# Attention rounds in the order transposes, scores, values, with VectorE's copy of the values behind two row maxima

## What was changed

On TensorE each round goes transposes, scores, values instead of values, transposes, scores; the waits that stood ahead of the values stand ahead of what now comes first, or of the scores, and the transposes wait for the copy of those before them (`pT_ready`). On VectorE the copy of the values moves behind the two row maxima of its round.

```diff
@@ -869,23 +869,24 @@
                         dve.wait_ge(xbias_ready, a.stage * NG + g + 1)
                         add_y(a.stage, g * GB + i, 1)
 
-                    evacuate_out(a, n, 0)
                     inverse_sum(Q + 5, 5)
                     if isinstance(b, FeedForward):
                         normalise_rows(b.stage, 1, 0)
                     row_max(Q + 6, 6, a.keys)
                     row_max(Q + 7, 7, a.keys)
+                    evacuate_out(a, n, 0)
                     qk(1)
                     qk(2)
                     if isinstance(b, FeedForward):
                         take_hT(b.stage, 1, 1, y_ps)
                     inverse_sum(Q + 6, 6)
 
-                    evacuate_out(a, n + 1, 1)
                     inverse_sum(Q + 7, 7)
                     if on:
                         row_max(Q + 8, 8, b.keys)
                         row_max(Q + 9, 9, b.keys)
+                    evacuate_out(a, n + 1, 1)
+                    if on:
                         qk(4)
                         qk(5)
                         if last_pair and not last and isinstance(nxt, FeedForward):
@@ -896,10 +897,10 @@
                             context_rest(two_ahead[1], par, (nxt if last_pair else a).turn * NG + two_ahead[1])
                         inverse_sum(Q + 8, 8)
 
-                        evacuate_out(a, n + 2, 2)
                         inverse_sum(Q + 9, 9)
                         row_max(Q + 10, 10, b.keys)
                         row_max(Q + 11, 11, b.keys)
+                        evacuate_out(a, n + 2, 2)
                         if two_ahead is not None:
                             normalise_rows(two_ahead[0], two_ahead[1], two_ahead[2])
                         update(0)
@@ -908,12 +909,12 @@
                         moments_of_new(a.stage, g * GB, 1, False)
                         inverse_sum(Q + 10, 10)
 
-                        evacuate_out(a, n + 3, 3)
                         inverse_sum(Q + 11, 11)
                         row_max(Q + 12, 12, b.keys)
+                        row_max(Q + 13, 13, b.keys)
+                        evacuate_out(a, n + 3, 3)
                         if two_ahead is not None:
                             shape_hT(two_ahead[0], two_ahead[1], y_ps)
-                        row_max(Q + 13, 13, b.keys)
                         v(3, o_ps)
                         if two_ahead is not None:
                             split_hT(two_ahead[0], two_ahead[1], par)
@@ -1054,6 +1055,7 @@
             def transpose_probs(Q, q, keys):
 
 
+                at_least(pe, pT_ready, Q)
                 hold(pe, probs_ready, Q + 2, pe_held)
                 for odd in range(2):
                     for h in range(4):
@@ -1151,10 +1153,10 @@
                             pe.wait_ge(v_ready, v_after + (0, 1, 2, 2)[i])
                             project_v(b, 1 - par, i, bank)
 
+                    transpose_probs(Q + 2, 2, a.keys)
+                    scores(a, n + 3, 3, par)
                     pe.wait_ge(v_ready, v_after)
                     weigh_values(a, n, 0, par)
-                    transpose_probs(Q + 2, 2, a.keys)
-                    scores(a, n + 3, 3, par)
                     pe.wait_ge(hT_ready, a.stage * NG + g + 2)
                     if last:
                         pe.wait_ge(w_split, (nxt.number + 1) * W_PARTS)
@@ -1166,11 +1168,11 @@
                     pe.wait_ge(act_qk_ready, act_before + b.qk_count(0))
                     qk(3)
 
-                    pe.wait_ge(dve_qk_ready, dve_before + b.qk_count(2))
-                    weigh_values(a, n + 1, 2, par)
                     transpose_probs(Q + 4, 4, a.keys)
                     pe.wait_ge(act_qk_ready, act_before + b.qk_count(3))
+                    pe.wait_ge(dve_qk_ready, dve_before + b.qk_count(2))
                     scores(b, n + 4, 4, 1 - par)
+                    weigh_values(a, n + 1, 2, par)
                     if not b.thin:
                         qk(4)
                         pe.wait_ge(outT_ready, n + 3)
@@ -1180,18 +1182,18 @@
                         qk(7)
                         pe.wait_ge(dve_qk_ready, dve_before + b.qk_count(5))
 
-                    weigh_values(a, n + 2, 4, par)
                     transpose_probs(Q + 6, 6, a.keys)
                     pe.wait_ge(act_qk_ready, act_before + len(ACT_CHUNKS))
                     pe.wait_ge(dve_qk_ready, dve_before + len(DVE_CHUNKS))
                     scores(b, n + 5, 5, 1 - par)
+                    weigh_values(a, n + 2, 4, par)
                     v(0, qk_ps)
                     project_out(a, g * GB, n + 2, 0)
                     v(1, qk_ps)
 
-                    weigh_values(a, n + 3, 6, par)
                     transpose_probs(Q + 8, 8, b.keys)
                     scores(b, n + 6, 6, 1 - par)
+                    weigh_values(a, n + 3, 6, par)
                     pe.wait_ge(y_taken, y_before + 2)
                     if not last_pair:
                         transpose_rows(a.stage, g + 2, y_ps)
```

## What the kernel has to compute

```python
def _mha(q, k, v):
    attn = jax.nn.softmax(jnp.einsum('bhqd,bhkd->bhqk', q, k) * SCALE, axis=-1)
    out = jnp.einsum('bhqk,bhkd->bhqd', attn, v)
    b, h, n, d = out.shape
    return out.transpose(0, 2, 1, 3).reshape(b, n, h * d)
for i in range(DEPTH):
    h = _ln(x, ln1_g[i], ln1_b[i])
    ...
    x = _mha(_heads(q), _heads(k), _heads(v)) @ w_sa_o[i] + b_sa_o[i] + x
    ...
```

## The kernel as it stood

| what | value |
|---|---|
| time, median of 3 runs (lowest to highest) | 2960.59 us (2957.71 to 2963.56) |
| profiled execution, its time / its span | 2962.79 us / 2961.0 us |
| granted TensorE clock, mean | 0.991 |
| busy: TensorE, ScalarE, VectorE, GpSimd | 95%, 73%, 69%, 45% |
| chain that ended last: TensorE, VectorE, issue, ScalarE | 84%, 8%, 4%, 3% |
| L780 row maximum (VectorE), x896, mean | 668 ns |
| L805 copy of the values (VectorE), x448, mean | 682 ns |
| L561 copy of the transposes (ScalarE), x448, mean | 1030 ns |
| L435 product with the reciprocal (GpSimd), x896, mean | 1014 ns |

### Its profile

One profiled execution on the slowest core, in us unless ns is written; L12 is line 12 of the kernel. 1 busy time (PEld: TensorE's weight loads), 2 busy tenths in 40 slices (PEclk: granted clock), 3 DMA queues, 4 the chain that ended last, 5 costly groups with the idle time before them and its releaser, 6 DMA issues.

```text
span 2961.0 us, 97196 instructions
## 1 busy us (share of the span) xinstructions
PE 2825.3 (95%) x33408; PEld 2528.0 (85%) x33408; DVE 2047.8 (69%) x5244; ACT 2171.4 (73%) x8512; POOL 1331.7 (45%) x1480
## 2 busy tenths in 40 slices
PE   6999998989999999999999999999899999999998
PEld 5888887777788888888888888888888888888888
DVE  5677766676776777666777766777666766767775
ACT  4777767868867777667777667777577776677775
POOL 3444455535534444454444344444344443444332
PEclk9999999998999999999999999999999999999999
DMA  4000000000000000000000000000000000000000
GB/s 109 1 4 3 0 1 12 0 11 27 18 19 1 22 9 0 26 9 1 22 9 17 9 10 0 30 1 18 17 1 22 9 0 20 15 0 1 2 0 16
DMA packets 39469, 36.42 MB, mean 12 GB/s; under 512 B 13008, under 2 KB 33744, under 8 KB 39088
## 3 DMA queue, kind: packets, MB, share of 16 engines
q1 hardware_dynamic: 39216, 33.14, 4.1%
HBM read 32.09 MB, written 1.05 MB: 11 GB/s over the span
## 4 chain that ended last, share of the span: by engine, by line
PE 84%; DVE 8%; issue 4%; ACT 3%; DVEq 1%; DMA 0%; POOL 0%; ACTq 0%; SPq 0%
PE o_ps L1073 14%; PE score_ps L1048 14%; PE y_ps L1086 12%; PE pT_both L1062 9%; PE qk_ps L1017 5%; PE qk_ps L1019 4%; PE qk_ps L1018 4%; PE y_ps L1017 3%; DVE qkT L790 3%; PE o_ps L1019 2%; PE y_ps L1018 2%; PE o_ps L1017 2%; PE y_ps L1019 2%; PE o_ps L1018 2%; PE y_ps L1281 2%
## 5 line engine op out<-in xcount | busy, mean ns | idle before, releaser
L435 POOL TENSOR_TENSOR probs<-probs,rinv 128x480 f32<-128x480 f32 (+1 forms) x896 | 901.0, 1014 | 1208.3 <-DVE rinv L785 1207.4
L552 ACT ACTIVATE probs<-score_ps,negmax 128x128 f32<-128x128 f32 (+1 forms) x3584 | 1248.0, 375 | 112.4 <-DVE negmax L780 112.4
L552 ACT ACTIVATION_READ_ACCUMULATOR probs<-score_ps,negmax 128x1 f32 x3584 | 787.0, 220 | 0.0
L780 DVE TENSOR_REDUCE negmax<-score_ps 128x4 f32<-128x480 f32 (+1 forms) x896 | 569.7, 668 | 225.8 <-PE score_ps L1048 223.2
L561 ACT ACTIVATE pT<-pT_both 128x1024 f32<-128x1024 f32 (+1 forms) x448 | 461.6, 1030 | 224.0 <-PE pT_both L1062 216.6
L1073 PE MATMUL o_ps<-pT,v_sb 120*64 120x128 f32 (+3 forms) x7168 | 490.4, 279 | 44.6 <-DVE qkT L790 25.4
L1048 PE MATMUL score_ps<-qkT 64*128 64x120 f32 (+3 forms) x7168 | 505.8, 281 | 18.7 <-ACT probs L552 16.0
L1073 PEld LDWEIGHTS o_ps<-pT,v_sb 120*64 120x64 f32 (+3 forms) x7168 | 382.6, 133 | 132.0 <-issue 89.2
L1048 PEld LDWEIGHTS score_ps<-qkT 64*128 64x128 f32 (+1 forms) x7168 | 442.2, 190 | 29.4 <-ACT probs L552 13.1
L1086 PEld LDWEIGHTS y_ps<-wo_sb,outT 128*128 128x128 f32 x3328 | 405.7, 192 | 35.9 <-issue 15.9
L805 DVE COPY outT<-o_ps 128x512 f32<-128x512 f32 (+1 forms) x448 | 305.7, 682 | 168.5 <-PE o_ps L1073 147.6
(11 more groups left out here) (139 smaller groups left out, 5066.1 us busy)
## 6 DMA issues: line engine op xcount, KB each, us to landing
w_raw<-L_xattn_w_qkv SPq DMA_DIRECT2D x12, 512.0 KB, 4.8
w_raw<-L_xattn_w_kv SPq DMA_DIRECT2D x8, 384.0 KB, 5.2
wo_sb<-L_xattn_w_sa_o SPq DMA_DIRECT2D x8, 256.0 KB
w_raw<-L_xattn_w_q SPq DMA_DIRECT2D x4, 512.0 KB, 3.7
wo_sb<-L_xattn_w_ca_o SPq DMA_DIRECT2D x8, 256.0 KB
obias<-out_biases SPq DMA_DIRECT2D x1, 1408.0 KB, 12.0
w_raw<-L_xattn_Wq SPq DMA_DIRECT2D x2, 512.0 KB, 4.3
wo_sb<-L_xattn_Wo SPq DMA_DIRECT2D x4, 256.0 KB
```

Source lines behind the costliest of these rows:

```text
L435: nc.gpsimd.tensor_tensor(p, p, r, ALU.mult).then_inc(probs_ready, 1)
L552: e = nc.scalar.activation(probs[:, q % 4, h, 0:keys], score_bank(q)[:, h, 0:keys], ACT.Exp, bias=negmax[:, q % 4, h:h + 1], accum_out=sum ...
L780: nc.vector.tensor_reduce(negmax[:, q % 4, :], score_bank(q)[:, :, 0:keys], AX.X, ALU.max, negate=True).then_inc(negmax_ready, 1)
```

## On the chip

Slower: a run takes 4.4% more time than it did.

The change made the kernel slower: 3092.98 us (median of 4 runs, 3089.59 to 3094.28) against 2959.68 us before, a ratio of 1.0445 with a 95% interval of 1.0432 to 1.0459. That is 133 us more, where 3034 us (74 us more) was forecast, with a range that ended at 3064. The profiled execution took 3089.59 us, its span is 3087.8 us, 126.8 us longer than the span before; the granted clock is the same (0.990 against 0.991).

A forecast was written before the change was run, and what follows sets the result against it. The prediction took TensorE to bound the kernel (busy 95% of the span). New waits of 93 us, less two credits of 10 us, added 73 us to 2960.6 us, giving 3034 us, range 2980 to 3064.

The forecast's parts named there:

- TensorE bounds, so each new wait adds in full: Whole kernel: TensorE is busy 95% of the span and 84% of the chain, so any new wait adds in full.
- Round 1's scores wait for ScalarE's chunk 3 as long as the values did for VectorE's chunk 2, so nothing is won or lost: Round 1: hiding VectorE's copy of qkT (25.4 us) is offset by scores waiting about 0.25 us for chunk 3.
- Round 2's scores wait 0.33 us for VectorE's chunk 7: Round 2: transposes end before VectorE's copy of chunk 7 lets scores start, a new wait of 0.33 us a group.
- Round 1's chunk 5 waits 0.55 us for the copy of the values: Round 1: chunk 5 writes o_ps, but VectorE copies the values only after two maxima; a wait of 0.55 us.
- Round 3's fourth value projection waits 0.15 us: Round 3: VectorE's copy of the values holds the fourth value projection by 0.15 us.
- 90 groups, 93 us: 90 groups followed by a group with eight chunks, each losing 0.33 + 0.55 + 0.15 us: 93 us.
- Less 20 us for small waits and for groups where VectorE runs ahead: Credit against the losses: 10 us for small waits on pT and v_sb, 10 us for groups where VectorE runs ahead.
- Thin attentions were left out: The sum counted only 90 groups followed by a group with eight chunks, with no term for thin attentions.
- The rival, that VectorE gets ahead and no copy is late (2935 us): VectorE, relieved of a copy ahead of the maxima, gets ahead; 25.4 us are won: 2935 us. Chance of faster 0.09.

## Afterwards

### Why the prediction named the right side and a size too small

The main cause of the 133 us is TensorE's new order, with the scores ahead of the values. The scores now follow right behind the chunks of q and k that they read, and the values stand right ahead of the chunk that overwrites their bank; both now meet a copy that is not done. With the transposes still first, but the values back ahead of the scores in every round and VectorE's old order, the kernel took 3006 us, 87 us less; what it still lacked to the kernel before is mainly another cost, 0.14 us a round for parting transposes and scores, which the change as made does not pay. With the values back ahead of the scores in round 2 alone 30 of the 133 us were won; in round 1 alone (and VectorE's copy first there) 33 us (56 us won in the full attentions, 29 us lost in the thin ones). VectorE's half by itself is not the cause: with TensorE's half alone the kernel took 3213 us, with VectorE's half alone 3323 us, with both 3093 us.

The forecast was 3034 us, and its range ended at 3064. Two of its steps failed: a credit of 20 us that did not come, and the thin attentions, left out, which cost 20 us. The other 14 us of the gap are waits of the scores that were reckoned too short, less one that was reckoned too long, and what lies outside the counted groups.

- **TensorE bounds, so each new wait adds in full.** Right. TensorE was 84% of the chain before, and the new waits of the full groups are found again in the length of their rounds.
- **Round 1's scores wait for ScalarE's chunk 3 as long as the values did for VectorE's chunk 2, so nothing is won or lost.** Right in kind: 25.4 us at the values became 24.3 us at the scores. Mis-sized: the forecast let unheld scores start when the transposes end, 0.61 us after they begin. Unheld, they start 0.52 us after, and held they started at 0.94: 0.42 us lost where 0.25 was reckoned.
- **Round 2's scores wait 0.33 us for VectorE's chunk 7.** Right in kind, mis-sized for the same reason: 0.93 against 0.52 us in the trace of a cross attention, and 40.6 us over 84 groups, 0.48 us each.
- **Round 1's chunk 5 waits 0.55 us for the copy of the values.** Too large: the weights of chunk 5 stood idle 0.24 us, and about 0.1 more went into the first matmul (0.39 us instead of 0.28). From chunk 4 to chunk 6 it takes 0.33 us more than before in the cross attentions. This error and the one on chunk 3 offset: rounds 0 and 1 together grew by 0.51 us in a group of a cross attention, 0.55 forecast. That this sum came out so near is luck.
- **Round 3's fourth value projection waits 0.15 us.** Right: 11.6 us over 84 groups, 0.14 each.
- **90 groups, 93 us.** These are 1.03 us for each. The 84 of them that are not the last of their attention took 95.0 us, or 103 us (1.23 us each) without the 8 us that only moved from the first group to the start of the kernel.
- **Less 20 us for small waits and for groups where VectorE runs ahead.** This step failed. The wait of the values for pT was 7.4 us and is 7.2; that for v_sb, 4.0 us, is gone, but one of 4.1 us for the copy of the values came in its place. Of the full groups' rounds only round 0 became shorter, by 0.32 us in most groups, and the wait that moved out of it was 0.27.
- **Thin attentions were left out.** This step failed too: 19.7 us, 18.4 of them in round 3, 1.31 us a group. There the scores stood 0.61 us for ScalarE's exponentials and started 1.31 us behind the transposes, 0.62 before. And as thin attentions have no fourth value projection, the output projection follows sooner and waits for hT, whose shaping now stands behind both maxima and the copy. Round 3 of a thin group, first before the change (one line), then after:

```profile
536.42 1.13 PE L1086 MATMUL y_ps<-wo_sb,outT 128*128 128x128 f32 x8 [0.29 <-issue]
...
556.42 1.16 PE L1049 MATMUL score_ps<-qkT 32*128 32x128 f32 x16 [0.61 <-ACT probs L552]
557.89 1.29 DVE L780 TENSOR_REDUCE negmax<-score_ps 128x4 f32<-128x512 f32 x2
...
559.21 0.69 DVE L805 COPY outT<-o_ps 64x512 f32<-64x512 f32 x1
559.94 0.54 DVE L744 TENSOR_SCALAR hT<-y_ps,norm_sb 128x256 f32<-128x256 f32 x1
560.59 1.13 PE L1088 MATMUL y_ps<-wo_sb,outT 128*128 128x128 f32 x8 [0.94 <-DVE hT L744]
```

The change also moved one maximum ahead of this shaping. That this move is the cause is not shown: with VectorE's old order put back, round 3 of the thin groups grew by the same 18.3 us, and TensorE waited for hT there too.
- **The rest** is 12 us at the start of the kernel, in last groups and between attentions, 8 of them the shift named above. So 73 (forecast) + 20 (no credit) + 20 (thin) + 14 (sizes and the rest) = 127 us of span.
- **The rival, that VectorE gets ahead and no copy is late (2935 us), did not come about.** VectorE did stop holding the values in round 1, but what holds TensorE in rounds 1 and 2 is a copy of 0.58 to 0.67 us that cannot begin before its own chunk ends. No slack ahead of it shortens that.

What stays open is why TensorE's clock falls in the thin attentions when round 1 has its values ahead of its scores. In rounds 1 and 2 of a thin group at full clock TensorE was idle 1.7 us in that run, 1.1 us with the whole change and 1.1 us with only the transposes moved first; the clock fell in 11, in none and in one of the 14 rounds 2. No run varies the waits by themselves.

### What to carry to other kernels

When the bounding engine's blocks are put in another order, write down for each block who reads its output next and who overwrites its bank next, and measure start to start, not busy time, what the new neighbours leave between: here a copy of 0.6 us plus the signal did not fit behind transposes that advance only 0.52 us. A block that fills time between a producer and its reader is doing work by where it stands. Count the short forms of a stage (here the thin attentions) by themselves, and take no credit for slack that no wait in the profile shows to be wanted.

### What the runs showed of the hardware

- The same three blocks take 2.58 us in the order values, transposes, scores and 2.72 us in the order transposes, values, scores, with no wait inside either: scores start 0.52 us behind the transposes' start, values 0.61 us, and the scores themselves take 0.06 us more behind values. Both transposes and scores use 64 partition rows a matmul, the values 120 or 128. The Trainium skill (TensorE: Matmul & The Clock Gate, Part 3: Packing small matmuls — row/col tiling) says that a weight load is pulled ahead of matmuls in flight when it targets rows of the array that do not conflict with theirs, or the background weight buffer. The 0.52 against 0.61 us agree with it; no run here varies the rows by themselves.
- A short wait costs more than the idle time that the profile gives it. The held scores show 0.26 us idle, yet started 0.42 us later than unheld ones, because the profile lets the transposes count as busy for 0.68 us though unheld scores start 0.52 us behind them. Held scores also took 1.16 us where unheld ones took 1.11.
- Behind long waits TensorE's granted clock fell to the lower of its two levels, half of the full one. With VectorE's old order under TensorE's new one, a thin group's transposes stood 2.21 us for GpSimd, and the blocks behind them ran at about half pace:

```profile
570.27 1.05 PE L1063 MATMUL pT_both<-ident,probs 64*128 64x64 f32 x16 [2.21 <-POOL probs L435]
571.40 2.08 PE L1048 MATMUL score_ps<-qkT 32*128 32x128 f32 x16
573.41 1.92 PE L1074 MATMUL o_ps<-pT,v_sb 128*32 128x128 f32 x16
```

The scores took 2.08 us where they took 1.16 before the change. The granted clock of this round 2 (570.27 to 577.94 us) was 0.55, and that of all 14 such rounds in this run between 0.50 and 0.74; with the whole change it was 1.00 in all 14. The mean granted clock of that attention was 0.87 (557 to 800 us), against 0.97 with the whole change and 0.96 before, in the windows of the same attention there. That the waits bring the clock down is a reading of these rows, not shown by a run that varies them alone.
